# Keys of the next group projected ahead of a query block, from an address at the queries' offset

## The edit

The projection of the next group's keys moves in TensorE's program from behind the product of probabilities and values to ahead of the projection of the queries, in the same set (g = 2). Its first bank now waits for the last copies of queries out of `qp`, and for the parts of the next group's x. The queries that follow, those of set 0 of the next group, wait bank by bank for the copies of the keys; before, those of set 1 did. On ScalarE the two copies of the keys move from behind the high parts of the output to right behind the first half of the exponentials, ahead of the first copy of queries. The parts of the key weights lie 128 bytes further down in `split_area`, right behind those of the queries; the value weights stay where they were.

```diff
--- before.py
+++ after.py
@@ -49,7 +49,7 @@
 LEAD = 48
 WARM = 9
 LINE = 512
-APART_X, APART_K, APART_V, APART_Q, APART_O, APART_DOWN, APART_Y = 448, 128, 128, 192, 64, 448, 64
+APART_X, APART_V, APART_Q, APART_O, APART_DOWN, APART_Y = 448, 128, 192, 64, 448, 64
 BIG = 3e38
 EPS = 1e-5
 HI, LO = 0, 1
@@ -319,9 +319,9 @@
         raw_wo = [carve(raw[:, g * RQ:], [(REP, D)])[0] for g in range(KV)]
         *raw_wk, raw_wv = carve(raw[:, KV * RQ:], [(DC, 2 * HD), (DC, 2 * HD), (DC, KV * HD)])
         n_q, n_k = 2 * DC * HEADS * HD, 2 * DC * KV * HD
-        at_k, at_v = n_q + APART_K // 4, n_q + n_k + APART_X // 4
+        at_v = n_q + n_k + APART_X // 4
         wq_sb, wk_sb, wv_sb = (split_area[:, a:b].rearrange("p (a c n) -> p a c n", a=2, c=DC)
-                               for a, b in ((0, n_q), (at_k, at_k + n_k), (at_v, at_v + n_k)))
+                               for a, b in ((0, n_q), (n_q, n_q + n_k), (at_v, at_v + n_k)))
         wo_sb = keep.wo_area[:, :].rearrange("p (a h d) -> p a h d", a=2, h=HEADS)
 
         xt_raw = local("xt_raw", [P, DC, GT])
@@ -583,10 +583,8 @@
                     if isinstance(s, int) and s == 0:
                         pe.wait_ge(w_lo, AT_WQ0[b])
                     need(pe, q_copied, 2 * s + b - 1)
-                    if g == 1:
-                        need(pe, k_copied, 2 * i + b + 1)
-                    if isinstance(s, int) and s == 0:
-                        pe.wait_ge(k_copied, b + 1)
+                    if g == 0:
+                        pe.wait_ge(k_copied, 2 * i + b + 1)
                     if g == 2 and not (isinstance(i, int) and i == 0):
                         pe.wait_ge(v_lo, 2 * i + b + 1)
                     for h in range(2 * b, 2 * b + 2):
@@ -598,7 +596,9 @@
 
             def project_k(i):
                 for b in range(2):
-                    pe.wait_ge(q_copied, 8 * i + b + 1)
+                    pe.wait_ge(q_copied, 8 * i + b - 1)
+                    if b == 0:
+                        pe.wait_ge(xt_lo, i + 1)
                     for g in range(2 * b, 2 * b + 2):
                         last = product(pe, qp[b][:, (g % 2) * GT:(g % 2 + 1) * GT],
                                        lambda a, c: wk_sb[:, a, c, g * HD:(g + 1) * HD],
@@ -728,6 +728,8 @@
                         transpose_x1(i - 1)
                     if not (last and g == 3):
                         scores(i + (g + 1) // KV, (g + 1) % KV)
+                    if g == 2 and not last:
+                        project_k(i + 1)
                     if not (last and g >= 2):
                         project_q(i + (g + 2) // KV, (g + 2) % KV)
                     if last and g == 3:
@@ -745,11 +747,8 @@
                     if last and g == 1:
                         pe.wait_ge(early.masks_staged, 1)
                         spread_max(pe, early, mp, keep.ones)
-                    if g == 2:
-                        if not last:
-                            project_k(i + 1)
-                        if last:
-                            transpose_x1(i - 1)
+                    if g == 2 and last:
+                        transpose_x1(i - 1)
                     if g == 3 and not last:
                         project_v(i + 1)
                         if not first:
@@ -892,6 +891,8 @@
                     for b in range(2):
                         if not (last and g == 3):
                             exps(*nxt, b)
+                        if g == 2 and b == 0 and not last:
+                            copy_k(i + 1)
                         if not (last and g >= 2) and not (first and g == 0):
                             copy_q(*nxt2, b)
                     if first and g == 0:
@@ -900,11 +901,8 @@
                     out_hi(i, g)
                     if g == 1 and not last:
                         xt_hi_of(i + 1)
-                    if g == 2:
-                        if not last:
-                            copy_k(i + 1)
-                        if last:
-                            copy_x1t(i - 1)
+                    if g == 2 and last:
+                        copy_x1t(i - 1)
                     if g == 3 and not last:
                         v_hi_of(i + 1)
                     if nearly and g in (1, 3):
```

## The program it belongs to

```python
def _local_attn(x, Wq, Wk, Wv, Wo):          # x: (4, 1024, 256), f32
    ...                                      # H = 16 heads, HK = 4 key heads, HD = 128, WIN = 64
    q = (x @ Wq).reshape(B, nb, WIN, HK, nrep, HD)
    k = (x @ Wk).reshape(B, nb, WIN, HK, HD)
    v = (x @ Wv).reshape(B, nb, WIN, HK, HD)
    ...                                      # kcat, vcat: the window before and this one
    scores = jnp.einsum('bnqhrd,bnkhd->bnhrqk', q, kcat) * scale
    scores = jnp.where(allowed[None, :, None, None], scores, NEG)
    attn = jax.nn.softmax(scores, axis=-1)
    out = jnp.einsum('bnhrqk,bnkhd->bnqhrd', attn, vcat)
    return out.reshape(B, T, H * HD) @ Wo
```

## Where the time went without the edit

| | before |
|---|---|
| time, median of 3 runs | 1159.94 us |
| time of the profiled execution | 1159.35 us |
| its span | 1157.5 us |
| PE (matmul) busy | 1143.9 us, 99% |
| PEld (weight load) busy | 1072.5 us, 93% |
| DVE (VectorE) busy | 858.5 us, 74% |
| ACT (ScalarE) busy | 624.9 us, 54% |
| granted TensorE clock, mean | 0.998 of full speed |
| group from 399.75 to 445.00 us: PE, DVE, ACT busy | 45.25, 31.61, 28.10 us |

### One profiled run, no edit

The page is one execution under the profiler, slowest core; times in us unless marked ns, Lnnn a source line. Parts: engine busy times, 40 slices in busy tenths (PEclk is TensorE's granted clock), DMA queues, the critical chain, the costliest instruction groups (busy, mean ns, idle before and its releaser), DMA issues.

```text
span 1157.5 us, 24092 instructions
## 1 busy us (share of the span) xinstructions
PE 1143.9 (99%) x8292; PEld 1072.5 (93%) x8292; DVE 858.5 (74%) x2601; ACT 624.9 (54%) x1794; POOL 67.9 (6%) x81
## 2 busy tenths in 40 slices
PE   9999999999999999999999999999999999999996
PEld 8999999999999999999999999888888888888885
DVE  6786676676766766867766788777887787878776
ACT  7766665665656656566656667434333333333332
POOL 4000000000000000000000002310000001000000
PEclk9999999999999999999999999999999999999999
DMA  7040100001001001001010001402020221202001
GB/s 228 19 158 10 36 1 35 27 9 36 27 9 36 27 9 36 26 10 36 0 36 27 9 27 45 138 1 73 22 74 19 73 67 43 72 18 73 19 20 36
DMA packets 38481, 48.33 MB, mean 42 GB/s; under 512 B 2473, under 2 KB 27753, under 8 KB 38441
## 3 DMA queue, kind: packets, MB, share of 16 engines
q1 hardware_dynamic: 38440, 47.83, 13.0%
HBM read 34.15 MB, written 12.88 MB: 41 GB/s over the span
## 4 chain that ended last, share of the span: by engine, by line
PE 92%; DVE 3%; ACT 3%; issue 1%; DMA 0%; POOL 0%; SPq 0%; POOLq 0%; DVEq 0%; ACTq 0%
PE bank L97 75%; PE bank L652 9%; PE bank L670 5%; ACT attn_prob L817 1%; PE bank L720 1%; PE bank L712 1%; PE bank L1274 1%; PE bank L1273 1%; DVE attn_prob L1002 0%; DMA raw<-wk 0%; DVE attn_neg_s L990 0%; DVE raw L1697 0%; DVE turned L963 0%; DVE raw L1717 0%; DVE wo_area L1664 0%
## 5 line engine op out<-in xcount | busy, mean ns | idle before, releaser
L817 ACT ACTIVATE attn_prob<-attn_neg_s,attn_neg_max 128x128 f32<-128x128 f32 x512 | 198.8, 390 | 105.8 <-DVE attn_neg_max L990 105.8
L97 PE MATMUL bank<-x1t_in,split_area 128*128 128x256 f32 x1908 | 238.2, 281 | 0.6 <-DVE split_area L963 0.4
L97 PEld LDWEIGHTS bank<-x1t_in,split_area 128*128 128x128 f32 x1908 | 225.7, 188 | 1.1 <-DVE split_area L963 0.6
L97 PE MATMUL bank<-wo_area,attn_o_sb 128*128 128x256 f32 x1536 | 187.3, 278 | 0.0
L97 PEld LDWEIGHTS bank<-wo_area,attn_o_sb 128*128 128x128 f32 x1536 | 180.1, 188 | 0.2
L963 DVE TENSOR_TENSOR turned<-bank,turned 128x512 fp32r<-128x512 f32 x128 | 82.5, 685 | 92.4 <-ACT turned L803 90.9
L1597 ACT ACTIVATE wo_area<-raw 128x512 fp32r<-128x512 f32 (+2 forms) x97 | 60.8, 628 | 159.1 <-DVE raw L1717 94.9
L97 PE MATMUL bank<-wo_area,split_area 128*128 128x512 f32 x552 | 142.0, 391 | 0.7 <-DVE wo_area L1664 0.6
L803 ACT ACTIVATE turned<-bank 128x512 fp32r<-128x512 f32 x128 | 69.9, 595 | 124.8 <-PE bank L670 124.8
L652 PE MATMUL bank<-attn_kt,attn_q_sb 128*128 128x128 f32 x1024 | 124.8, 275 | 0.0
L97 PEld LDWEIGHTS bank<-wo_area,split_area 128*128 128x128 f32 x552 | 101.2, 188 | 20.7 <-DVE wo_area L1664 1.6
(11 more groups left out here) (180 smaller groups left out, 1659.0 us busy)
## 6 DMA issues: line engine op xcount, KB each, us to landing
attn_xt_raw<-x_t SPq DMA_DIRECT2D x16, 256.0 KB, 2.6
attn_x_res<-x SPq DMA_DIRECT2D x16, 256.0 KB, 2.8
x_dram<-x_cur SPq DMA_DIRECT2D x16, 256.0 KB, 3.0
x1t_dram<-x1t_cur SPq DMA_DIRECT2D x16, 256.0 KB, 2.1
x1t_in<-x1t_dram SPq DMA_DIRECT2D x8, 512.0 KB, 6.7
ffn_x_res<-x_dram SPq DMA_DIRECT2D x8, 512.0 KB, 3.9
out<-ffn_summed SPq DMA_DIRECT2D x7, 512.0 KB, 2.8
raw<-wo SPq DMA_DIRECT2D x4, 512.0 KB, 4.9
```

The costliest lines, as they stand in the source:

```text
L97: last = eng.matmul(out, stationary(a, c), moving(b, c), start=start and m == 0, stop=stop and m == n - 1, skip_group_check=True)
L817: last = act.activation(out, src, ACT.Exp, bias=neg_max[:, n:n + 1], scale=-1.0, accum_out=row_sum[:, n:n + 1])
```

## A guess before measuring

TensorE was taken to bound the kernel: 6.0 us of waits less 1.5 us saved on the keys gives +4.5 us, perhaps a few tenths more in the first group; forecast 1164.7 us, range 1161.6 to 1167.0.

## On the chip

The kernel now needs 0.60% more time.

The changed kernel takes 1166.82 us (median of 5 runs, 1166.31 to 1167.60) against 1159.94 us before: 6.9 us slower, a ratio of 1.0060 with a 95% interval of 1.0049 to 1.0072. The span of the profiled execution went from 1157.5 to 1164.8 us, at a granted clock of 0.999 of full speed, so the clock has no part in it.

A forecast was written before the change was run, and what follows sets the result against it.

The forecast's parts named there:

- TensorE has no slack, so its waits add to the time.: In the changed third set, PE is busy all 45.25 us of a group, so any wait adds to the time.
- The copy can't start before the first half of the exponentials is done, 2.5 us after the block's start, and the queries start 0.4 us late.: ScalarE's first key-bank copy starts at 402.62 us at the earliest; queries wait 0.4 us, 6.0 us over 15 groups.
- The second bank's copy and the later exponentials cost nothing more.: On ScalarE, second copy ends by 403.8 us, in time; second-half exponentials slip 2.4 us, with no second wait expected.
- 0.10 us a group is saved on the keys.: Third set's 24 key matmuls speed up from 2.83 us to the queries' 2.73, saving 1.5 us in 15 groups.
- the missing switch: TensorE changes operands between blocks once less in the third set; with the address, expected to save 0.10 us a group.
- 15 equal waits, and a few tenths for the first group: +4.5 us.: Whole kernel: 6.0 us of query waits less 1.5 us saved; ScalarE's weight splitting may add tenths in the first group.
- The other side, a gain of 0.6 us a group by one switch fewer.: TensorE gains 0.6 us a group against 0.4 lost, giving about 1157 us; chance of faster by over 0.2%: 0.06.

## Review

### Why the prediction was right, and what it under-sized

The main cause: the queries of the next group, now right behind the keys in the same two PSUM banks, wait for ScalarE's copy of the first bank of keys, and ScalarE starts that copy only when the four exponentials ahead of it are done. The queries start 3.16 us after the keys where 2.73 us would do. With the copies put ahead of and between those exponentials, and the carrying of the old keys ahead of the maxima on VectorE, everything else of the change kept, the kernel took 1158.67 us against 1159.46 us for the kernel before on that chip, where the change as it stands took 1166.82 against 1159.94 us. At the old address of the key weights the same step is worth 5.9 us (1167.58 to 1161.67 us).

- *TensorE has no slack, so its waits add to the time.* Right. The middle groups grew from 45.19 to 45.54 us and nothing was given back later.
- *The copy can't start before the first half of the exponentials is done, 2.5 us after the block's start, and the queries start 0.4 us late.* Right: the copy started at 2.53 us, and the delay was 0.43 us.
- *The second bank's copy and the later exponentials cost nothing more.* Right in the groups of the middle, where the sum was read. The second half of the exponentials came 2.3 us later, the set's other blocks kept their lengths, and with the keys' copies put ahead of the first half of the exponentials, which made that half later too, there was no wait in this set. Not so at the end: in the next to last group the next values waited 0.28 us longer for a copy of queries, and the last group grew by 0.45 us; with the early copies both stayed (0.28 and 0.42 us), so these 0.7 us are a cost of the order and not of the keys' wait.
- *0.10 us a group is saved on the keys.* Right in size: queries and keys took 5.56 us before, and 5.45 us once they run back to back without a wait. But the prediction put this down to the new address and the missing switch without telling which, and it takes both. With the new address alone, in the old order, the keys kept their 2.83 us and the kernel took 1160.46 us, 1.0 us more than the kernel before; with the keys' copies placed early, the kernel took 3.0 us more with the key weights at the old address than at the new one (1161.67 against 1158.67 us).
- *15 equal waits, and a few tenths for the first group: +4.5 us.* This is the term that was mis-sized; measured were +6.9 us, in the stated range. The 13 groups of the middle cost 0.35 us each and not 0.30. The first group cost 0.83 us, for the copies waited there until VectorE had carried the last window of keys to the front of the key buffer, behind a weight split. The next to last cost 1.0 us: its exponentials start late, since both engines prepare the second layer, and the keys' copy stood behind them. The sum was read from one group of the middle and multiplied; the groups that carry extra work should have been read by themselves. Another 0.45 us lie in the last group, and 0.44 us ahead of the first of these sets. Of the latter a part at least is not the order's: with the address alone changed, that set also started 0.18 us later than before, and with the order alone changed 0.21 us. What the rest of it is, was not isolated.
- *The other side, a gain of 0.6 us a group by one switch fewer.* It did not come: with the early copies, so without any wait, the gain was 0.09 us a group.

The Trainium skill (TensorE: Matmul & The Clock Gate, "Back-to-back issue gap") gives N/2.4 + 2.5 ns for the gap of an isolated matmul at full clock, which is an estimate of 109 ns for 256 columns. The blocks of these traces ran at 114 or 118 ns a matmul, weight load and all, a little above it at either pace. The small gain on the keys is the step between these two paces: 24 times 4 ns is 0.1 us.

### What to carry to other kernels

A block moved ahead of another that shares its buffers turns a copy that nobody waited for into one on the critical path; look where that copy stands in the copying engine's program, not only how long it takes, and move it together with the block. Compare the start of the copy with the end of the producing block, in an ordinary iteration and in those that carry extra work. Then read the wait from the weight loads or the block starts, since the view of pipelined matmuls shows less than half of it (2.4 of 5.8 us here). And compare what stays when the wait is taken out: here 0.7 us in the last two groups did.

### What the hardware showed that I had not expected

Blocks of 256-column matmuls run at one of two paces, 0.114 or 0.118 us a matmul (24 loads from first start to last end in 2.81 or 2.90 us), and the pace is not a block's own. Key weights 128 bytes apart from those of the queries run slow behind the scores, and then the queries behind them do too (5.66 us for 48, against 5.45), but in the first group the same 48 took 5.45 us. With the key weights at the new address but behind the product with the values, which is slow in all kernels here (1.49 us for 12 loads), keys and then the output projection are slow, at 2.90 us each, though the latter runs at 2.81 us in the kernel before.

I found no simple rule. The pace is not just taken over from the block before: in the kernel before the output projection is fast behind slow keys, and in most sets it is fast behind the slow product with the values. A pause does not always reset it either: after the wait the queries of the changed kernel ran at the fast pace in 11 of the 13 groups of the middle, and at the slow one in two, of which this is the first:

```profile
406.88 2.89 PEld L97 LDWEIGHTS bank<-x1t_in,split_area 128*128 128x128 f32 x24 [0.35 <-ACT attn_kt L847]
```

And the queries of the fourth set take 2.75 and 2.83 us in turns from group to group in every kernel but the one with the address alone, where they take 2.74 us in all groups of the middle. What in the addresses decides it was not isolated: 128 bytes of one operand were moved, at two places in the order.
